# Splitting the attention matrix in halves of the keys, and reordering its casts

## The diff under test

ScalarE's cast of `a_h` and GpSimd's subtraction for `a_l` are each made in two instructions, one for each half of the keys, with a semaphore of its own for the first half. `mix` runs its last four products by halves of the keys, and waits for the first half of `a_l` before the first two and for the second before the others (in the last samples for the whole). In ScalarE's order the casts of `a_h` come ahead of the cast of the values. The product of `u` comes behind the first rows of x1 instead of in their midst, one more idle product is run at the start, and a gap of 160 bytes a partition is taken out behind `t_l`, so that the tiles behind it move.

```diff
         gap_ahead_of_t = sb("gap_ahead_of_t", [P, 16])
         t_h = sb("t_h", [P, 2, DT, S], F32R)
         t_l = sb("t_l", [P, 2, DT, S], F32R)
-        gap_behind_t = sb("gap_behind_t", [P, 40])
         v_h = sb("v_h", [P, NV, ST, D], F32R)
         v_l = sb("v_l", [P, NV, ST, D], F32R)
         neg_max = sb("neg_max", [P, ST])
...
         s_done, max_done, top_done, bias_done = sem("s_done"), sem("max_done"), sem("top_done"), sem("bias_done")
         e_done, rden_done, a_done = sem("e_done"), sem("rden_done"), sem("a_done")
         at_done, ah_done, al_done = sem("at_done"), sem("ah_done"), sem("al_done")
+        ah_first, al_first = sem("ah_first"), sem("al_first")
         cut_done, blocks_done = sem("cut_done"), sem("blocks_done")
         a_stored = [sem(f"a_stored{n}") for n in range(2)]
         a_loaded = [sem(f"a_loaded{n}") for n in range(2)]
...
         block = ctx.enter_context(nc.Block())
-        IDLE = 15
+        IDLE = 16
         @block.sync
         def _(sp):
...
                                         a_h[:, i % 2].bitcast(F32).rearrange("p k (s b j) -> p (k s) b j", s=ST, b=QB),
                                         ALU.subtract).then_inc(al_done, 1)
+            def a_low_halves(i):
+
+                for k in range(ST):
+                    pool.wait_ge((ah_first, ah_done)[k], i + 1)
+                    nc.gpsimd.tensor_tensor(a_l[:, i % 2, k, :].rearrange("p (s b j) -> p s b j", s=ST, b=QB),
+                                            keys_of(i)[:, k * ST:(k + 1) * ST],
+                                            a_h[:, i % 2, k, :].bitcast(F32).rearrange("p (s b j) -> p s b j", s=ST, b=QB),
+                                            ALU.subtract).then_inc((al_first, al_done)[k], 1)
+
+
             for j in range(1, B):
                 pool.wait_ge(x_loaded[j % NX], 16 * (j // NX + 1))
                 if j == 1:
...
                 pool.wait_ge(xh_done, j + 1)
                 nc.gpsimd.tensor_tensor(x_l[:, j % 2], x_col[:, j % NX], x_h[:, j % 2].bitcast(F32), ALU.subtract).then_inc(xs_done, 1)
                 if j >= 4:
-                    a_low(j - 4)
-            a_low(B - 4)
+                    a_low_halves(j - 4)
+            a_low_halves(B - 4)
             i = B - 3
             pool.wait_ge(a_loaded[i % 2], 16 * QB * (i // 2 + 1))
             pool.wait_ge(av_done, i - 1)
...
                 for t, c0 in enumerate(halves):
                     split_product(o_ps[:, i % NP, t, :], [(w_h[:, c, c0], x_l[:, n, c, :]) for c in range(DT)], start=False)
                 if i == 0:
-                    pe.wait_ge(ld["cond"], 16)
-                    pe.wait_ge(ld["wp"], 16)
-                    vector_product(u_ps, wp_in, condT).then_inc(prep_pe["u"], 1)
                     pe.wait_ge(prep_sb["wl"], 1)
                 for t, c0 in enumerate(halves):
                     last = split_product(o_ps[:, i % NP, t, :], [(w_l[:, c, c0], x_h[:, n, c, :]) for c in range(DT)], start=False)
...
                     split_product(o_ps[:, i % NP, t, :],
                                   [(v_h[:, m, k, c0], a_h[:, n, k, :]) for k in range(ST)]
                                   + [(v_l[:, m, k, c0], a_h[:, n, k, :]) for k in range(ST)], start=False)
-                if i < BY_DMA:
-                    pe.wait_ge(al_done, i + 1)
-                else:
-                    pe.wait_ge(al2_done, i - BY_DMA + 1)
-                for t in range(DT):
-                    c0 = slice(t * P, (t + 1) * P)
-                    last = split_product(o_ps[:, i % NP, t, :], [(v_h[:, m, k, c0], a_l[:, n, k, :]) for k in range(ST)], start=False)
+                for k in range(ST):
+                    if k == 0 and i < B - 3:
+                        pe.wait_ge(al_first, i + 1)
+                    else:
+                        pe.wait_ge(al_done, i + 1)
+                    for t in range(DT):
+                        last = split_product(o_ps[:, i % NP, t, :], [(v_h[:, m, k, t * P:(t + 1) * P], a_l[:, n, k, :])], start=False)
                 last.then_inc(av_done, 1)
             def half(i, t):
...
             pe.wait_ge(prep_sb["wh"], 1)
             pe.wait_ge(prep_sb["wh_diagonal"], 1)
             rows_of_x1(0)
+            pe.wait_ge(ld["cond"], 16)
+            pe.wait_ge(ld["wp"], 16)
+            vector_product(u_ps, wp_in, condT).then_inc(prep_pe["u"], 1)
             pe.wait_ge(ld["wq1"], 16)
             vector_product(q1_ps, wq1_in, condT)
             pe.wait_ge(prep_sb["u"], 1)
...
             def a_high(i):
                 act.wait_ge(a_loaded[i % 2], 16 * QB * (i // 2 + 1))
-                copy(a_h[:, i % 2].rearrange("p k (s b j) -> p (k s) b j", s=ST, b=QB), keys_of(i)).then_inc(ah_done, 1)
+                for k in range(ST):
+                    copy(a_h[:, i % 2, k, :].rearrange("p (s b j) -> p s b j", s=ST, b=QB),
+                         keys_of(i)[:, k * ST:(k + 1) * ST]).then_inc((ah_first, ah_done)[k], 1)
             def exponent(i):
                 act.wait_ge(bias_done, i + 1)
...
                 normalise(i)
                 if i >= 1:
                     t_high(i + 1)
-                v_high(i + 1)
                 if i >= 1:
                     a_high(i - 1)
+                v_high(i + 1)
             x1_high(B - 1)
             act.wait_ge(x1l_done, B)
             copy(xw_last[:], o_ps[:, (B - 1) % NP, 1, :]).then_inc(xw_kept, 1)
```

## The computation

```python
x = x + (gelu(cond @ W_proj + b_proj) @ W_u)[:, None, :] + einsum('bnd,dc->bnc', x, W_e)
# then, with X2 = x and X1 = cond broadcast over the positions:
Q1 = X1e @ Wq1 + bq1;  K1 = X1e @ Wk1 + bk1
Q2 = X2 @ Wq2 + bq2;   K2 = X2 @ Wk2 + bk2
V = concat([X1e, X2], -1) @ Wv + bv
A = softmax(Q2 @ K2.T / 16, -1) - alpha * softmax(Q1 @ K1.T / 16, -1)
out = x + A @ V
```

## Where the time went without the edit

| what | value |
|---|---|
| median of 3 runs | 243.12 us (242.78 to 243.61) |
| the profiled execution: its time | 245.44 us |
| the profiled execution: its span | 243.6 us |
| granted TensorE clock | 0.999 |
| TensorE busy (products) | 236.5 us, 97% |
| VectorE busy | 165.7 us, 68% |
| ScalarE busy | 153.8 us, 63% |
| GpSimd busy | 120.7 us, 50% |
| casts of a_h (128x512) | 29, median 630 ns |
| ScalarE idle before a_h, for the keys' DMA | 2.1 us in 4 waits, longest 1.5 us |
| idle before products, or their weight loads, for a_l | 1.7 us in 6 waits |
| GpSimd idle before a_l, for a_h | 95.3 us in all |
| TensorE idle before the last half mix that needs ScalarE's a_h | 0.21 us |

### One profiled run, no edit

How to read it: one execution, slowest core, us unless ns; L and a number is a source line. 1 busy time by engine, 2 the same in 40 slices (tenths; PEclk the granted TensorE clock), 3 DMA queues, 4 the chain that set the end, 5 groups by cost and what they waited for, 6 DMA issues and landing times.

```text
span 243.6 us, 5538 instructions
## 1 busy us (share of the span) xinstructions
PE 236.5 (97%) x2003; PEld 233.9 (96%) x2003; DVE 165.7 (68%) x418; ACT 153.8 (63%) x400; POOL 120.7 (50%) x101
## 2 busy tenths in 40 slices
PE   7999999999999999999999999999999999999993
PEld 6999999999889999999999999999999999999992
DVE  3377767876557876666668766676677666766782
ACT  4646666667666666776666667766656677665763
POOL 2474066645266654445666554446665544562240
PEclk9999999999999999999999999999999999999999
DMA  6900434456354544555453555554445455244204
GB/s 233 349 30 0 131 100 165 130 172 171 104 171 133 168 136 164 174 145 157 136 150 134 159 168 166 172 147 123 151 149 159 143 172 170 86 138 171 87 0 175
DMA packets 32714, 35.26 MB, mean 145 GB/s; under 512 B 4016, under 2 KB 19632, under 8 KB 32688
## 3 DMA queue, kind: packets, MB, share of 16 engines
q1 hardware_dynamic: 32256, 34.75, 45.4%
q10 hardware_dynamic: 432, 0.17, 0.3%
HBM read 18.65 MB, written 16.25 MB: 143 GB/s over the span
## 4 chain that ended last, share of the span: by engine, by line
ACT 43%; DVE 24%; DMA 12%; PE 10%; issue 7%; SPq 2%; POOL 1%; DVEq 0%
ACT a_cut L560 12%; DVE x_l L640 9%; ACT e_nat L550 7%; ACT x_h L530 7%; DVE neg_max L666 7%; ACT t_h L536 7%; DMA a_dram<-a_blocks 6%; ACT a_h L545 5%; DMA a_keys<-a_dram 5%; ACT v_h L541 4%; PE o_ps L289 3%; DVE neg_top L673 2%; DVE exp_bias L675 2%; SPq L215 2%; DVE r_den L679 2%
## 5 line engine op out<-in xcount | busy, mean ns | idle before, releaser
L252 POOL TENSOR_TENSOR a_l<-a_keys,a_h 128x512 fp32r<-128x512 f32 x30 | 38.8, 1294 | 95.3 <-ACT a_h L545 95.2
L550 ACT ACTIVATE e_nat<-s_ps,exp_bias 128x256 f32<-128x256 f32 x64 | 29.8, 471 | 64.6 <-DVE exp_bias L675 64.6
L262 POOL TENSOR_TENSOR x_h<-x_col,zeros 128x512 fp32r<-128x512 f32 x31 | 40.0, 1291 | 12.1 <-DMA x_col<-in_x_columns 7.5
L661 DVE STREAM_TRANSPOSE a_blocks<-a_cut 128x512 f32<-128x512 f32 x30 | 21.3, 712 | 33.8 <-ACT a_cut L560 33.7
L264 POOL TENSOR_TENSOR x_l<-x_col,x_h 128x512 fp32r<-128x512 f32 x31 | 40.4, 1303 | 2.4
L560 ACT ACTIVATE a_cut<-e_nat,neg_alpha_p,r_den 128x256 f32<-128x256 f32 x60 | 32.9, 595 | 6.8 <-DVE r_den L679 6.8
L640 DVE SCALAR_TENSOR_TENSOR x_l<-o_ps,rT,x_h 128x256 fp32r<-128x256 f32 x64 | 28.0, 479 | 9.4 <-ACT x_h L530 9.4
L647 DVE SCALAR_TENSOR_TENSOR t_l<-t_ps,h0T,t_h 128x256 fp32r<-128x256 f32 x64 | 28.0, 480 | 1.9 <-ACT t_h L536 1.5
L530 ACT ACTIVATE x_h<-o_ps,rT 128x256 fp32r<-128x256 f32 x64 | 27.1, 481 | 1.9 <-PE o_ps L289 1.4
L536 ACT ACTIVATE t_h<-t_ps,h0T 128x256 fp32r<-128x256 f32 x64 | 26.2, 459 | 1.4 <-PE t_ps L289 1.4
L289 PE MATMUL o_ps<-a_h,v_h 128*128 128x256 f32 x126 | 25.0, 280 | 1.4 <-ACT a_h L545 1.0
(11 more groups left out here) (113 smaller groups left out, 517.8 us busy)
## 6 DMA issues: line engine op xcount, KB each, us to landing
x_col<-in_x_columns SPq DMA_DIRECT2D x32, 256.0 KB, 3.3
out<-o_sb SPq DMA_DIRECT2D x31, 256.0 KB, 3.4
a_dram<-a_blocks SPq DMA_DIRECT2D x30, 256.0 KB, 2.3
a_keys<-a_dram SPq DMA_DIRECT2D x120, 64.0 KB, 2.0
wv_in<-in_wv_rows SPq DMA_DIRECT2D x2, 256.0 KB, 5.6
wk2T_in<-in_wk_columns SPq DMA_DIRECT2D x1, 257.0 KB, 4.4
we_in<-in_we_rows SPq DMA_DIRECT2D x1, 256.0 KB, 3.2
wp_in<-in_wp_rows SPq DMA_DIRECT2D x1, 256.0 KB, 3.4
```

The lines of the kernel that those rows point to most:

```text
L252: nc.gpsimd.tensor_tensor(a_l[:, i % 2].rearrange("p k (s b j) -> p (k s) b j", s=ST, b=QB), keys_of(i), a_h[:, i % 2].bitcast(F32).rearra ...
L262: nc.gpsimd.tensor_tensor(x_h[:, j % 2], x_col[:, j % NX], zeros[:], ALU.add).then_inc(xh_done, 1)
L550: last = activation(e_nat[:, s, :], s_ps[:, s, :], ACT.Exp, bias=exp_bias[:, s:s + 1], accum_out=den[:, s:s + 1])
```

## Measured

Slower: a run takes 1.9% more time than it did.

| | before | after |
|---|---|---|
| median of 10 runs each | 243.41 us (242.78 to 243.71) | 247.77 us (246.66 to 249.57) |
| ratio | | 1.0187, 95% interval 1.0158 to 1.0215 |
| the profiled execution: time, span | 245.44, 243.6 us | 247.84, 246.0 us |

The account below looks back on a forecast made before the run. The prediction took a closed ring of ScalarE and VectorE, 6.92 us a turn, to pace the loop, not TensorE alone. 2.3 + 0.4 + 0.3 - 0.8 = +2.2 us gave 245.3 us, range 242.2 to 247.6.

Parts of the forecast that it names:

- the ring: ScalarE and VectorE, exponent to next exponent: a closed loop without a gap, 6.92 us a turn, nothing in it waiting for TensorE.
- the forecast's 0.05 us a turn: TensorE's 60 products: its own pace was put at perhaps 0.05 us a turn faster than the loop's.
- The longer cast: ScalarE's a_h cast in two instructions: holds it some 0.6 us instead of 0.52, 0.08 us over 29 turns, +2.3 us.
- The earlier need of the keys: ScalarE's a_h cast asks for the keys about 0.5 us earlier; four casts waited for that DMA already: +0.4 us.
- The gain: Last half mix's 0.21 us wait for a_l and few turns with late keys: up to 1 us, 0.8 us taken off.
- The start: u's product moves behind w_l's, r's product follows some 0.6 us later, partly hidden behind loads and the table: +0.3 us.
- The rival that the forecast named: TensorE sets the pace through 0.05 us stalls around a_l; change removes them, 241.5 us; any faster outcome had chance 0.25.

## Looking back

### Why the prediction was right about the way and wrong about the size

The forecast was 245.3 us, slower; 247.8 us was measured, just outside the range of 242.2 to 247.6. It saw half of the loss and mis-sized the other half.

**The main cause of the outcome is that both of the change's moves on ScalarE lengthen a ring that has no slack: the cast in two instructions cost 2.2 us when made alone, and its place ahead of the cast of the values 2.3 us.** In each turn ScalarE goes from the normalised exponent through t_h, v_h and a_h to x_h without a gap, VectorE goes on through x_l and the maximum, and the next exponent waits for that. Whatever is added to ScalarE there, or makes it wait there, delays the next exponent. TensorE, busy for 97% of the span, has little slack itself (the forecast's 0.05 us a turn was an estimate that no run measured), but the timeline shows no wait for it in the ring. With the new order VectorE has no idle time left in front of x_l either (9.4 us over the whole span before, 1.5 us after): v_l ends at about the same time as x_h there, so the ring then has two ways through ScalarE's casts, and the trace doesn't tell which of them ends last.

*The longer cast: right, and in size.* The forecast said that two casts of 256 columns hold ScalarE 0.60 us instead of 0.52 and make a turn 0.08 us longer, in 29 turns 2.3 us. With the cast in halves alone the kernel took 245.69 us beside 243.54, a ratio of 1.0093, 2.2 us; the casts held ScalarE 0.61 us. In the changed kernel the turn went from 6.92 to 7.00 us. With the cast made whole again in the changed kernel the turn was 6.93 us and the time 245.70 us, 1.6 us less than the changed one by the ratios and 2.1 us by the medians. The Trainium skill bears this out: "ScalarE: Activation LUTs", under "What ACT_TABLE_LOAD costs", gives an activation with immediate scale and bias 186 ns and 0.833 ns for each column, and an overlap of about 93 ns between two; by that, an estimate, one more instruction costs 186 - 93 = 93 ns a turn. The traces agree: the cast of 256 columns took 403 ns in the mean, and the turn grew by 80 to 100 ns.

*The earlier need of the keys: the step that failed.* The forecast put 0.4 us on it. With the order of the two casts alone changed, the kernel took 246.07 us beside 243.54, a ratio of 1.0096, 2.3 us. The interval of the ratio is 1.0061 to 1.0132, 1.5 to 3.2 us. Plain turns stayed at 6.92 us; single turns grew. The keys come by DMA, a store of A's blocks and then four loads. In a plain turn the cast of a_h stood 7.23 us behind the issue of the store before, and 6.77 us with the new order, and most keys land in less. But for the first keys this distance was only 6.23 us before, in a profile in which they weren't waited for; in another kernel with the old order they were, by 0.17 us. With the new order ScalarE asked for them at 5.86 us and waited 1.01 us, the same in the changed kernel (1.03 us), and the turn took 8.1 and 8.2 us. About 0.4 of the 1.01 us is the earlier request; the rest is that these keys landed after 6.87 us and not within 6.23, and why they did isn't shown. With the old order kept in this one turn that turn fell to 6.99 us and the kernel to 244.59 us, a ratio of 1.0066. What the traces show of the rest is keys that land late somewhere in the loop: in that kernel's trace two of them stopped ScalarE by 0.90 and 0.99 us. The mistake was to count the waits of one profile, four of them, and to price them in the mean, and not to look at the distance between store and cast in each turn, the first above all. The 2.3 us stand on the ratio. The traces give the place and not the size: with the order alone changed ScalarE waited 1.2 us for keys in all, against 2.1 us in the profile of before and 0.5 and 0.6 us in two others with the old order, and single profiles differ in where the late keys fall. How the remaining 1.6 us come about in a typical execution stays open.

*The gain: none was found.* The forecast took off 0.8 us, for the last half mix's wait for a_l and for late keys. All that isn't on ScalarE and isn't u's product (GpSimd's halves, the last products by halves, the idle product, the moved tiles) gave a ratio of 0.9987 (0.9961 to 1.0014), 0.3 us less, which can't be told from nothing; the interval would hold a gain of 0.8 us too. The traces show why little is to be had. TensorE's wait for a_l did go: the mean of these products fell from 287 ns before to 278 ns in the changed kernel, and to 279 ns already with the order of the casts alone changed. But the products behind t_h rose from 279 to 298 ns, so TensorE waits there instead. Conversely, with the cast in halves alone a_l came later, its products took 301 ns, and the turn was the same within 0.02 us as in the changed kernel. The wait for a_l lies beside the ring. A late key stops ScalarE itself, ahead of GpSimd, so that GpSimd's halves can hardly give that time back; this is argued, not measured. The rival that the forecast named, that small stalls of TensorE around a_l set the pace with 0.05 us a turn, fails by the turn: with halves, the new order of the products and the moved tiles in place it was 6.93 us, where it was 6.92 before.

*The start: the forecast said 0.3 us for u's product.* With u's product moved alone the ratio was 1.0018 (0.9987 to 1.0048), from -0.3 to 1.2 us, which can't be told from nothing and fits the 0.3 us. In the profiles it depends on how the first products run: after a quick start the first exponent came at 20.4 us with u in its old place and at 21.2 us in the new, after a slow one at 21.15 and 21.26 us in the old and 21.35 us in the new. So in these profiles 0.7 to 0.8 us of cost show after a quick start, which three of eight had, and 0.1 to 0.2 us after a slow one.

The parts multiply to 1.0195 where the whole measured 1.0187, so within the intervals no part of the loss is left over.

### What to carry to other kernels

A tuned kernel can have two bounds close to each other: look for the ring of instructions with no idle time in front of them, turn after turn, before trusting a busy share of 97%, and don't take a page's chain for proof where two bounds are that close: here it went over to TensorE with the order of two casts, at a turn of 6.92 us as before, and stayed with ScalarE and VectorE when the turn alone grew by 0.10 us. Splitting an instruction on such a ring to hand on its first half costs one instruction's fixed part in every turn, 0.08 to 0.10 us here, and what was handed on earlier only moved TensorE's wait to another place. Before an operation that waits for a DMA is moved earlier, measure from the issue that starts the transfer to the operation in every turn, the first and the shortest above all, and not only in the steady state.

### What the runs showed of the hardware

The first products differ from one execution to the next. In the trace before, the first four products of x1's rows took 0.71 us; this row is from the profile before:

```profile
5.06 0.71 PE L289 MATMUL o_ps<-x_h,w_h 128*128 128x256 f32 x4 [0.47 <-ACT w_h L519]
```

and this one from the kernel with the order of the casts alone changed, whose TensorE program is the same (columns as in the timelines):

```profile
5.08 1.20 PE L289 MATMUL o_ps<-x_h,w_h 128*128 128x256 f32 x4 [0.33 <-ACT w_h L519]
```

The granted clock is 1.00 in this stretch in both, the higher of its two levels, so the records don't say why. Of the eight traces three had these four products in 0.69 to 0.71 us, four in 1.19 to 1.20 us and one in 1.00 us. In the two traces shown the first exponent came at 20.45 us and, after the slow start, at 21.15 us.

The path through DRAM isn't steady: in the traces the cast of a_h that waited for it began 6.5 to 8.8 us after the issue of the store. The last store of the output landed 1.9 us after its issue in most profiles, 2.5 us in that of before and 3.1 us in one. The Trainium skill, "DMA: Bandwidth & Descriptors", under "Latency and other measured facts", gives memory's access latency as 0.2 us in the mean and 2 us at high load. The traces show a spread of 1.2 us for the last store; no run here varied the load, so that the load is its reason isn't shown.
